# Three layers of pairwise products and a small tower: sums leave in 64-byte pieces, the outputs leave as one row, and the tail's work is laid out anew

## The chip, the core and the metric

The kernel runs on one core of one Trainium2 chip. The metric is the device time of one execution in microseconds (us). A core has TensorE (PE in the rows; PEld is its weight load), VectorE (DVE), ScalarE (ACT), GpSimd (POOL) and SyncE (SP), which run side by side, each through its own instructions in order, and wait for each other by semaphores. 16 DMA engines move data between the chip's memory (HBM) and the core's.

## What is computed

For each of 512 samples 16 rows of 256 numbers are gathered from 16 tables. Three layers multiply every pair of rows, weigh the 256 products with a matrix for 16 outputs, add a bias, cut at zero and sum over the 256 columns. From the second layer on, one side of the pairs is the sums of the layer before. The three sets of sums and 16 dense numbers go through a tower 64 -> 512 -> 256 -> 1.

```python
e = jnp.stack([tbl_f[ids[:, f]] for f in range(16)], axis=1)      # 512 x 16 x 256
xk = e
for i in range(3):
    z = einsum('bfe,bge->bfge', e, xk).reshape(B, 256, 256)
    z = relu(einsum('bcl,oc->bol', swapaxes(z, 1, 2), Ws[i]) + bs[i][None, :, None])
    z = sum(z, axis=-1)                                           # 512 x 16
    outs.append(z)
    xk = broadcast_to(z[:, :, None], (B, 16, 256))
h = concatenate(outs + [dense_ctx], axis=1)                       # 512 x 64
h = maximum(h @ W_top1 + b_top1, 0)
h = maximum(h @ W_top2 + b_top2, 0)
y = h @ W_top3                                                    # 512 x 1
```

## The kernel before

**Tiles and passes.** The samples go through in 16 passes of 32. A pass n gathers four tiles of 128 rows by indirect DMAs that GpSimd issues (L362, into `X`), TensorE transposes them (L707, into `T`), ScalarE copies them to `XT` (L409), and VectorE and GpSimd make the products of pairs (L344, into `PR`), each a part of the rows. TensorE contracts them with the first layer's weights (L735, into `Y`), and ScalarE cuts at zero and sums (L436) into `zz`. The second and third layers run one and two passes behind, as stages: VectorE multiplies the sums with a mask (L593, `zx`), TensorE spreads them over the rows (L757, `ZB`), VectorE multiplies them with `U` (L609, `prod`), and ScalarE sums (L448). In the last stages VectorE and GpSimd take a part of these sums.

**Queues.** GpSimd's order is: products of pass n, then the four gathers of pass n + 2. TensorE's pass n holds: contraction of one half of pass n - 1, the spread, the transposes of pass n + 1, a piece of the tower, the contraction of the other half. VectorE's first products of a pass wait for the contraction of two passes back.

**The tower.** It works on four chunks of 128 samples. For chunks 0 and 1 it runs inside the loop. Chunks 2 (`LAST - 1`) and 3 (`LAST`) run in the tail, behind the last pass. SP carries the sums to the tower's input `H` by way of HBM: L311 stores the sums of a chunk and layer as rows, waits until they have landed, and L314 loads them into `H`. There are nine such pairs. In `zz` the last index holds four sums of layer 0 and behind them four of layer 1, so that one partition's sums for a chunk and layer are four pieces of 16 bytes; in `z2` (layer 2) they are 64 bytes in one. The last chunk's later sums don't go this way: TensorE selects them (L767) and ScalarE copies them to `H` (L471).

**The tail.** TensorE: first layer of chunk 2 (L774), spread of the last stage (L757), second layer of chunk 2 (L781), the bias product of chunk 3 (L877), selections (L767), first layer of chunk 3 (L774), its second layer turned round (L889, into `last_psum`), the output of chunk 2 (L788). ScalarE reads chunk 2's second layer (L466) and output (L476); VectorE weighs and sums chunk 3's second layer to one value per partition, `y_last` (L695). SP then stores `y_sb` (384 values of chunks 0 to 2, one row; L327) and `y_last` (128 partitions, 4 bytes each; L329), and the program ends when both have landed.

Of the kernel before, what the change touches and what calls it, by code (L numbers as in the profile page):

```python
# [84 lines left out]
def build(nc, table, ids, vocab, ident, mask_g, spread, sel, w0, w1l, w2l, b0row, bias,  # L85
          w1, w2, b2, w3, b2row, w3row, dense, out):
    ctx = ExitStack()
    with ctx:
# [15 lines left out]
        XT = sb("XT", [P, NV, NQ, NC, HC])  # L104
        PR = sb("PR", [P, 2, NQ, NC, GB, COLS])
        U = sb("U", [P, (NS + 2) * 2 * SB * F])
        zz = sb("zz", [P, NS + 1, 2 * SB])
        z2 = sb("z2", [P, NU, SB])
        zx = sb("zx", [P, 2 * SB, F])
        prod = sb("prod", [P, NPR, 2 * SB, F, F])  # L110
# [76 lines left out]
        h_ready = sem("h_ready")  # L187
        h1_ready = sem("h1_ready")
        h1_dve = sem("h1_dve")
        last_done = sem("last_done")  # L190
        h2_ready = sem("h2_ready")
        y_done = sem("y_done")
# [44 lines left out]

        def sum_to(half):
            s, l = half
            return zz[:, s + 1, SB:2 * SB] if l == 0 else z2[:, s - 1, :]  # L240

        def sums_of(k):

            n0, n1 = PC * k, PC * (k + 1)
            return zz[:, n0:n1, 0:SB], zz[:, n0 + 1:n1 + 1, SB:2 * SB], z2[:, n0:n1, :]

        def stage_u(s):
            return U[:, s * P:(s + 1) * P].rearrange("q (b f) -> q b f", f=F)
# [23 lines left out]
            return YD[:, P + PW * c:P + PW * (c + 1)] if k < FLOW else T_bank[1][0][:, PW * c:PW * (c + 1)]  # L272

        def output_psum(k):
            return YD[0:1, 3 * P:4 * P] if k < FLOW else T_bank[0][1][0:1, 2 * P:3 * P]

        def selected_psum(k, l):

# [13 lines left out]
        @block.sync  # L292
        def _(sp):
            sp.dma_start(ids_sb[:], ids).then_inc(ids_in, 16)
            sp.dma_start(ident_sb[:], ident).then_inc(ident_in, 16)
            sp.dma_start(bias_sb[:], bias).then_inc(bias_in, 16)
            for tile, src in ((w1l_sb, w1l), (w2l_sb, w2l), (w0_sb, w0), (mask_g_sb, mask_g),
                              (b0row_sb, b0row)):
                sp.dma_start(tile[:], src).then_inc(consts_in, 16)
            sp.wait_ge(xt_ready, 1)  # L300
            sp.dma_start(spread_sb[:], spread).then_inc(spread_in, 16)
            sp.wait_ge(xt_ready, 2 * NQ)
            for tile, src in ((sel_sb, sel), (w1_sb, w1), (w2_sb, w2), (b2_sb, b2), (w3_sb, w3),
                              (b2row_sb, b2row), (w3row_sb, w3row)):
                sp.dma_start(tile[:], src).then_inc(weights_in, 16)
            sp.dma_start(H[ROWS:KROWS, :], dense).then_inc(dense_in, 16)
            sp.wait_ge(zeroed, 1)

            def to_rows(k, l, landed):

                sp.dma_start(rows[k, l].rearrange("p (n b) -> p n b", b=SB), sums_of(k)[l])\  # L311
                    .then_inc(sums_out[k], 16)
                sp.wait_ge(sums_out[k], 16 * (l + 1))
                sp.dma_start(H[TR * l:TR * l + F, PW * k:PW * (k + 1)].rearrange("q (g i) -> q g i", g=P // F),  # L314
                             rows[k, l].rearrange("(g q) i -> q g i", q=F)).then_inc(landed, 16)

            for k in range(NK):
                sp.wait_ge(z0_ready, 2 * PC * (k + 1))
                to_rows(k, 0, h_in if k < LAST else h_last_in)
                if k < LAST:  # L320
                    wait_sums(sp, (PC * (k + 1) - 1, 0))
                    to_rows(k, 1, h_in)
                if k < FLOW:
                    wait_sums(sp, (PC * (k + 1), 1))
                    to_rows(k, 2, h_in)
            sp.wait_ge(y_done, LAST)
            sp.dma_start(out[:, 0:PW * LAST], y_sb[:, 0:PW * LAST]).then_inc(stored, 16)  # L327
            sp.wait_ge(last_done, 1)
            sp.dma_start(out[:, PW * LAST:B].rearrange("x (n y) -> (x n) y", y=1), y_last[:]).then_inc(stored, 16)  # L329
            sp.wait_ge(stored, 32)  # L330

        def multiply(eng, pr, x0, x1, rect):

# [68 lines left out]
        def _(act):  # L402
# [28 lines left out]
            def sum_y(n, h):  # L431
                act.wait_ge(y_ready, 2 * n + h + 1)
                for b in range(CB):
                    y = Y[:, h, b * COLS:(b + 1) * COLS]
                    k = CB * h + b
                    last = act.activation(y, y, ACT.Relu, bias=bias2[:], scale=2.0,  # L436
                                          accum_out=zz[:, n, k:k + 1])
                last.then_inc(z0_ready, 1)

            def sum_prod(half, part=None):  # L440
# [92 lines left out]
            sum_prod((NU - 4, 1), [3])  # L533
            sum_y(NU - 1, 1)
            read_u(NU - 1, (1,))
            relu_prod((NU - 2, 1))
            read_selected(LAST - 1, 2)
            sum_prod((NU - 1, 0))
            read_hidden1(LAST - 1, 0)
            read_hidden1(LAST - 1, 1)  # L540
# [1 line left out]
            sum_prod((NU, 1))  # L542
            read_selected(LAST, 1)
            read_selected(LAST, 2)
            read_hidden2(LAST - 1, 0)
            for c in range(2):
                act.wait_ge(hidden1, 2 * LAST + 1)
                act.activation(h1_of(LAST, c), hidden1_psum(LAST, 0)[:, c, :], ACT.Relu).then_inc(h1_ready, 1)
            read_hidden2(LAST - 1, 1)
            read_output(LAST - 1)  # L550

        @block.vector
        def _(dve):
# [17 lines left out]
            dve.memset(minus_half[:], -0.5).then_inc(minus_half_ready, 1)  # L571
            dve.memset(ones[:], 1.0).then_inc(minus_half_ready, 1)
            dve.memset(H[0:ROWS, :], 0.0).then_inc(zeroed, 1)
            link(dve.memset(zz[:, 0, SB:2 * SB], 0.0))
            dve.wait_ge(bias_in, 16)
            dve.tensor_scalar(bias2[:], bias_sb[:, 0:1], 2.0, None, ALU.mult)\
                .then_inc(bias2_ready, 1)
# [5 lines left out]
            def spread_z(s, part=None):  # L583
                b0, b1 = piece_blocks(s, part)
                if s < NU and b0 < SB:
                    dve.wait_ge(z0_ready, 2 * s + (1 if b1 == CB else 2))
                if s >= 1 and b1 > SB:
                    wait_sums(dve, (s - 1, 0))
                wait(dve, zb_ready, s if part is None and s < NU else
                     max(piece(*p) for p, (c0, c1) in zip([(NU - 3, None)] + PIECES, [(0, 2 * SB)] + PIECE_BLOCKS)  # L590
                         if c0 < b1 and b0 < c1 and piece(*p) < piece(s, part)))
                nb = b1 - b0
                dve.tensor_tensor(  # L593
                    zx[:, b0:b1, :],
                    zz[:, s, b0:b1].rearrange("q (b x) -> q b x", x=1).broadcast_to([P, nb, F]),
                    (mask_g_sb[:] if (s, part) == (NU - 1, 0) else mask_g_ps).rearrange("q (x g) -> q x g", x=1).broadcast_to([P, nb, F]),
                    ALU.mult).then_inc(zx_ready, 1)

            def outer(s, ls, part=None):
                for half in STAGES:  # L600
# [86 lines left out]
            sum_fold((NU - 2, 1))  # L687
            sum_prod((NU, 1))
            dve.wait_ge(weights_in, 16 * 7)
            dve.wait_ge(hidden1, 2 * LAST + 2)  # L690
            for c in range(2):
                dve.tensor_scalar(h1_of(LAST, 2 + c), hidden1_psum(LAST, 1)[:, c, :], 0.0, None, ALU.max)\
# [6 lines left out]
        def _(pe):  # L699
# [169 lines left out]
            pe.wait_ge(u_read, NU)  # L869
            for half in range(2):  # L870
                first_hidden(LAST - 1, half)
            spread_rows(NU)
            pe.wait_ge(h1_ready, 2 * LAST)
            second_hidden(LAST - 1, 0)
# [6 lines left out]
            pe.wait_ge(h_ready, 3)  # L881
            for half in range(2):
                first_hidden(LAST, half)
            for q in range(HC1):
                if q < 2:
                    pe.wait_ge(h1_ready, 2 * LAST + 1 + q)
                else:
                    pe.wait_ge(h1_dve, q - 1)
                tile = pe.matmul(last_psum, h1_of(LAST, q), w2_sb[:, q, :], start=False, stop=q == HC1 - 1)  # L889
            tile.then_inc(hidden2, 1)  # L890
            pe.wait_ge(h2_ready, 2 * LAST)
            outputs(LAST - 1)


def layout(inputs):
# [59 lines left out]
```

## Time and profile before

| | before |
|---|---|
| median of 3 runs (lowest to highest) | 177.59 us (174.42 to 179.15) |
| profiled execution: time / span | 176.37 us / 174.6 us |
| mean granted TensorE clock | 0.957 |
| busy: TensorE, VectorE, ScalarE, GpSimd | 81%, 84%, 70%, 73% of the span |
| packets of the SP queue's DMAs | 7434 |

The span goes from the first to the last instruction of the profiled execution, the time lies 1.8 us above it. Busy shares are means over a start, a steady part (from about 45 to 140 us) and a tail, which have different limits, so the rows below are taken from single stretches. A granted clock of 1.00 is 2.4 GHz, 0.50 is 1.2 GHz.

### The profile page before, as it was taken

The page shows a single profiled execution, that of the slowest core. Times are in us where ns is not written, and L with a number is a line of the kernel's source. Part 1 is how long each engine was busy: PE and PEld are TensorE (multiplying, and loading weights), DVE is VectorE, ACT ScalarE, POOL GpSimd, SP SyncE. Part 2 cuts the span into 40 slices and gives each one's busy share as a digit, 9 for nine tenths or more (in the row PEclk, how much of TensorE's full clock was granted, in tenths as well). Part 3 has the DMA queues.
Part 4 walks back from the last instruction along what each step waited for, and adds up shares of the span by engine and source line. Part 5 has one row for each costly group of instructions (what it writes and reads, how often), then busy time and mean ns, then how long its engine had stood idle before and what let it go on. Part 6 is the DMA issues. An engine that isn't in the chain of part 4 may idle for free.

```text
span 174.6 us, 6389 instructions
## 1 busy us (share of the span) xinstructions
PE 142.3 (81%) x2672; PEld 97.4 (56%) x2672; DVE 146.1 (84%) x141; ACT 122.7 (70%) x429; POOL 127.4 (73%) x88
## 2 busy tenths in 40 slices
PE   1966999996967996989739998889999999959800
PEld 1953577564645554656427565557666664558600
DVE  3279999999999999999994699999999998794200
ACT  2043181869795999899945899997989899893300
POOL 1777749797979797979897879797979499840000
PEclk9998799999999999999996999999999999987995
DMA  2344471313132313131432122212222000000000
GB/s 61 93 112 111 139 228 50 113 37 92 34 94 36 90 32 92 36 96 34 69 58 77 47 63 65 66 60 60 62 66 58 2 4 2 4 6 0 4 0 0
DMA packets 10671, 10.26 MB, mean 59 GB/s; under 512 B 7446, under 2 KB 8344, under 8 KB 10650
## 3 DMA queue, kind: packets, MB, share of 16 engines
q0 software_dynamic: 3072, 8.39, 18.1%
q1 hardware_dynamic: 7434, 1.58, 4.4%
q8 instruction: 14, 0.23, 0.5%
q14 instruction: 7, 0.06, 0.1%
q10 hardware_dynamic: 144, 0.00, 0.0%
HBM read 9.89 MB, written 0.08 MB: 57 GB/s over the span
## 4 chain that ended last, share of the span: by engine, by line
PE 32%; POOL 18%; ACT 7%; DMA 6%; issue 5%; DVE 2%; DVEq 0%; POOLq 0%
PE Y L735 14%; POOL X L362 9%; POOL PR L344 9%; DMA X<-in_table,idx 3%; ACT prod L448 3%; PE YD L781 3%; PE T L707 2%; ACT Y L436 2%; PE T L781 2%; PE YD L720 2%; PE ZB L757 2%; DMA H<-sums_rows 2%; PE Y L741 1%; DVE PR L344 1%; PE T L889 1%
## 5 line engine op out<-in xcount | busy, mean ns | idle before, releaser
L344 DVE TENSOR_TENSOR PR<-T,XT 128x1024 f32<-128x1024 f32 (+5 forms) x70 | 102.1, 1505 | 8.0 <-ACT XT L409 4.6
L362 POOL DMA_INDIRECT X<-in_table,idx x64 | 61.6, 963 | 20.9 <-issue 14.4
L735 PE MATMUL Y<-PR,w_sb 128*32 128x272 f32 x1024 | 67.7, 403 | 7.6 <-DVE PR L344 7.0
L344 POOL TENSOR_TENSOR PR<-XT 128x2048 f32<-128x2048 f32 (+1 forms) x15 | 57.9, 3860 | 5.4 <-PE Y L741 3.2
L448 ACT ACTIVATE prod<-prod,bias_sb 128x256 f32<-128x256 f32 x114 | 56.3, 502 | 0.7 <-DVE prod L609 0.7
L735 PEld LDWEIGHTS Y<-PR,w_sb 128*32 128x32 f32 x1024 | 30.9, 112 | 30.8 <-issue 9.8
L609 DVE TENSOR_TENSOR prod<-U,ZB 128x2048 f32<-128x2048 f32 (+2 forms) x18 | 33.9, 1893 | 0.5 <-PE ZB L757 0.5
L409 ACT ACTIVATE XT<-T 128x1024 f32<-128x1024 f32 (+1 forms) x18 | 16.7, 927 | 21.0 <-PE T L707 11.2
L436 ACT ACTIVATE Y<-Y,bias 128x136 f32<-128x136 f32 x64 | 21.6, 337 | 10.2 <-PE Y L741 9.8
L707 PE MATMUL T<-ident_sb,X 128*128 128x128 f32 x128 | 21.0, 302 | 7.0 <-DMA X<-in_table,idx 7.0
L707 PEld LDWEIGHTS T<-ident_sb,X 128*128 128x128 f32 x128 | 17.6, 210 | 8.5 <-DMA X<-in_table,idx 8.3
L448 ACT ACTIVATION_READ_ACCUMULATOR prod<-prod,bias_sb 128x1 f32 x114 | 22.2, 195 | 0.0
L415 ACT ACTIVATE PR<-XT 128x1024 f32<-128x1024 f32 x16 | 16.9, 1055 | 0.1
L741 PEld LDWEIGHTS Y<-minus_half,b0row_sb 1*32 1x32 f32 x256 | 4.9, 103 | 14.2 <-issue 14.2
L436 ACT ACTIVATION_READ_ACCUMULATOR Y<-Y,bias 128x1 f32 x64 | 12.6, 198 | 0.0
L720 PE MATMUL YD<-XT,w1l_sb 128*32 128x64 f32 x512 | 10.8, 222 | 0.0
L720 PE MATMUL YD<-XT,w2l_sb 128*32 128x64 f32 x480 | 9.8, 220 | 0.0
L795 PE MATMUL ZB<-ident_sb 128*128 128x128 f32 x36 | 6.6, 361 | 3.7 <-DMA ident_sb<-in_ident 3.7
L720 PEld LDWEIGHTS YD<-XT,w1l_sb 128*32 128x32 f32 x512 | 8.2, 109 | 0.8
L741 PE MATMUL Y<-minus_half,b0row_sb 1*32 1x32 f32 x256 | 8.4, 202 | 0.0
L757 PE MATMUL ZB<-zx,spread_sb 128*128 128x128 f32 (+2 forms) x32 | 7.6, 321 | 0.9 <-DVE zx L593 0.6
L795 PEld LDWEIGHTS ZB<-ident_sb 128*128 128x128 f32 x36 | 6.2, 269 | 3.7 <-DMA ident_sb<-in_ident 3.7
(74 smaller groups left out, 95.3 us busy)
## 6 DMA issues: line engine op xcount, KB each, us to landing
X<-in_table,idx POOLq DMA_INDIRECT x64, 2.8
w_sb<-in_w SPq DMA_DIRECT2D x1, 512.0 KB
w_sb<-in_w SPq DMA_DIRECT2D x1, 226.0 KB
H<-sums_rows SPq DMA_DIRECT2D x9, 8.0 KB, 1.7
sel_sb<-in_sel SPq DMA_DIRECT2D x1, 128.0 KB
w3row_sb<-in_w3row SPq DMA_DIRECT2D x1, 128.0 KB
sums_rows<-zz SPq DMA_DIRECT2D x7, 8.0 KB, 3.8
ident_sb<-in_ident SPq DMA_DIRECT2D x1, 64.0 KB, 2.5
```

The costliest lines, as they stand in the source:

```text
L344: return eng.tensor_tensor(pr, x0.broadcast_to(shape), x1.broadcast_to(shape), ALU.mult)
L362: pool.indirect_dma_start(out=X[:, n % NV, g, :], out_offset=None, in_=table, in_offset=bass.IndirectOffsetOnAxis(ap=idx[:, NT * n + g:NT ...
L409: act.activation(x, t, ACT.Copy).then_inc(xt_ready, len(qs))
L415: act.activation(pr[:, :, PAIRS:COLS], x.rearrange("q (n f) -> q n f", f=F), ACT.Square, scale=ROOT_HALF).then_inc(squared, 1)
L436: last = act.activation(y, y, ACT.Relu, bias=bias2[:], scale=2.0, accum_out=zz[:, n, k:k + 1])
L448: last = act.activation(q, q, ACT.Relu, bias=bias_sb[:, l + 1:l + 2], accum_out=sum_to(half)[:, b:b + 1])
L609: dve.tensor_tensor(prod[:, s % NPR, b0:b1, :, :], stage_u(s)[:, b0:b1, :].rearrange("q b (f x) -> q b f x", x=1) .broadcast_to([P, nb, F, ...
L707: last = pe.transpose(T[:, v, h, c, :], X[:, v, 2 * h:2 * h + 2, :].rearrange("q g (e c) -> q c (g e)", c=NC) [:, c, :], ident_sb[:])
L720: last = pe.matmul(u_psum(n, l)[TR * j:TR * j + TR, :], (w1l_sb, w2l_sb)[l][:, c, :], XT[:, v, :, c, CB * F * j:CB * F * (j + 1)], start=c ...
L735: pe.matmul(Y[TR * j:TR * j + TR, h, 0:YC], w0_sb[:, c, :], PR[:, v, h, c, CB * j:CB * (j + 1), :].rearrange("q b s -> q (b s)"), start=c ...
L741: last = pe.matmul(out_d[:, :, PAIRS:COLS], b0row_sb[:], minus_half[:].rearrange("q (b f) -> q b f", b=CB), start=False, stop=True)
L795: pe.matmul(to, ident_sb[:], ident_sb[:], start=True, stop=True)
```

## The change

- `zz` gets the layer as an index ahead of the pass, so that four passes' sums of one layer lie side by side: 64 bytes per partition. The seven stores from `zz` go in 128 pieces of 64 bytes in place of 512 of 16.
- VectorE's mask product reads both layers of `zz` by one more dimension; where a stage holds a part of both layers it is split into two instructions.
- `y_last` is turned to a row by a product with the identity on TensorE; ScalarE copies the outputs of chunks 2 and 3 (256 values) to `y_sb` in one instruction, and one store takes the 512 values.
- The output of chunk 2 stands ahead of the last chunk's second layer on TensorE; VectorE reads chunk 2's second layer in place of ScalarE.
- Five products of the identity with itself (`keep_busy`; nobody reads what they write) stand between chunk 2's first layer and the last spread.
- ScalarE reads chunk 2's selected sums ahead of the relu of 1,024 columns (L457), not behind it.

```diff
-        zz = sb("zz", [P, NS + 1, 2 * SB])
+        zz = sb("zz", [P, 2, NS + 1, SB])
...
-            return zz[:, n0:n1, 0:SB], zz[:, n0 + 1:n1 + 1, SB:2 * SB], z2[:, n0:n1, :]
+            return zz[:, 0, n0:n1, :], zz[:, 1, n0 + 1:n1 + 1, :], z2[:, n0:n1, :]
...
-            return YD[0:1, 3 * P:4 * P] if k < FLOW else T_bank[0][1][0:1, 2 * P:3 * P]
+            return YD[0:1, 3 * P:4 * P] if k < FLOW else T_bank[0][1][0:1, P * k:P * (k + 1)]
...
             sp.wait_ge(y_done, LAST)
-            sp.dma_start(out[:, 0:PW * LAST], y_sb[:, 0:PW * LAST]).then_inc(stored, 16)
-            sp.wait_ge(last_done, 1)
-            sp.dma_start(out[:, PW * LAST:B].rearrange("x (n y) -> (x n) y", y=1), y_last[:]).then_inc(stored, 16)
-            sp.wait_ge(stored, 32)
+            sp.dma_start(out, y_sb[:]).then_inc(stored, 16)
+            sp.wait_ge(stored, 16)
...
             read_u(NU - 1, (1,))
+            read_selected(LAST - 1, 2)
             relu_prod((NU - 2, 1))
-            read_selected(LAST - 1, 2)
...
-            read_hidden2(LAST - 1, 0)
...
-            read_hidden2(LAST - 1, 1)
-            read_output(LAST - 1)
+            act.wait_ge(output, LAST + 1)
+            act.activation(y_sb[:, PW * (LAST - 1):B], T_bank[0][1][0:1, P * (LAST - 1):P * (LAST + 1)], ACT.Copy)\
+                .then_inc(y_done, 1)
...
+                if (b0, b1) == (0, 2 * SB):
+                    shape = [P, 2, SB, F]
+                    last = dve.tensor_tensor(
+                        zx.rearrange("q (l b) g -> q l b g", l=2),
+                        zz[:, :, s, :].rearrange("q l (b x) -> q l b x", x=1).broadcast_to(shape),
+                        mask.rearrange("q (x y g) -> q x y g", x=1, y=1).broadcast_to(shape), ALU.mult)
+                else:
+                    for l in range(2):
...
             dve.wait_ge(weights_in, 16 * 7)
+            dve.wait_ge(hidden2, 2 * LAST)
+            for c in range(HC2):
+                dve.tensor_scalar(h2[:, c, :], hidden2_psum(LAST - 1, c), b2_sb[:, c:c + 1], 0.0, ALU.add,
+                                  ALU.max).then_inc(h2_dve, 1)
             dve.wait_ge(hidden1, 2 * LAST + 2)
...
                 first_hidden(LAST - 1, half)
+            keep_busy(T_bank[1][0][:, 0:P], 5)
             spread_rows(NU)
...
                 first_hidden(LAST, half)
+            pe.wait_ge(h2_dve, HC2)
+            outputs(LAST - 1)
             for q in range(HC1):
...
-            pe.wait_ge(h2_ready, 2 * LAST)
-            outputs(LAST - 1)
+            pe.wait_ge(last_done, 1)
+            pe.matmul(output_psum(LAST), y_last[:], ident_sb[:], start=True, stop=True).then_inc(output, 1)
```

TensorE's queue before, from the last stage but one to chunk 2's second layer (a row is a line, an operation, its output and inputs, its shape and count):

```order
L757 MATMUL ZB<-zx,spread_sb 128x96
L774 MATMUL YD<-H,w_sb 128x128 x2
L774 MATMUL T<-H,w_sb 128x128 x2
L757 MATMUL T<-zx,spread_sb 128x64
L781 MATMUL T<-h,w_sb 128x128 x8
```

The same place in the changed kernel:

```order
L773 MATMUL ZB<-zx,spread_sb 128x96
L790 MATMUL YD<-H,w_sb 128x128 x2
L790 MATMUL T<-H,w_sb 128x128 x2
L811 MATMUL T<-ident_sb 128x128 x5
L773 MATMUL T<-zx,spread_sb 128x64
L797 MATMUL T<-h,w_sb 128x128 x8
```

The five fillers (L811) stand between chunk 2's first layer and the last spread; the rest is the same with other line numbers.

TensorE's last rows before, from the selections of chunk 3 on:

```order
L767 MATMUL Y<-zz,sel_sb 32x16 x8
L767 MATMUL Y<-z,sel_sb 32x16 x8
L774 MATMUL Y<-H,w_sb 128x128 x2
L774 MATMUL YD<-H,w_sb 128x128 x2
L889 MATMUL T<-w_sb,h 128x256 x4
L788 MATMUL T<-h,w_sb 1x128 x2
```

And in the changed kernel:

```order
L783 MATMUL Y<-zz,sel_sb 32x16 x8
L783 MATMUL Y<-z,sel_sb 32x16 x8
L790 MATMUL Y<-H,w_sb 128x128 x2
L790 MATMUL YD<-H,w_sb 128x128 x2
L804 MATMUL T<-h,w_sb 1x128 x2
L908 MATMUL T<-w_sb,h 128x256 x4
L911 MATMUL T<-ident_sb,y_last 1x128
```

Chunk 2's output (L788, now L804) has moved ahead of chunk 3's second layer (L889, now L908), and the product that turns `y_last` (L911) stands last.

SP's last DMAs before, with the shape of what is moved:

```order
L311 DMA sums_rows<-zz 512x1x4
L314 DMA H<-sums_rows 16x8x16
L311 DMA sums_rows<-zz 512x1x4
L314 DMA H<-sums_rows 16x8x16
L327 DMA out<-y_sb 1x384
L329 DMA out<-y_last 128x1
```

And in the changed kernel:

```order
L313 DMA sums_rows<-zz 128x16
L316 DMA H<-sums_rows 16x8x16
L313 DMA sums_rows<-zz 128x16
L316 DMA H<-sums_rows 16x8x16
L329 DMA out<-y_sb 1x512
```

The stores from `zz` have 128 pieces of 16 values where they had 512 of 4, and of the two stores to `out` one is left.

## Rows read from the trace of the kernel before

**Rows 1.** SP's DMA issues at the end: start us, us, engine, line, operation
```profile
165.83 0.25 SPq L327 DMA_DIRECT2D out<-y_sb  x1
166.12 0.36 SPq L329 DMA_DIRECT2D out<-y_last  x1
```
**Rows 2.** Waits of SP's queue: who, for whom, us in total, times, longest
```profile
SPq L88 <- DMA out<-y_last: 7.7, 1, 7.7
```
**Rows 3.** Window: length, busy us (instructions) by engine, clock, DMA share, GB/s
```profile
168.00:174.60 6.60, 0.00 (x0) 0.00 (x0) 0.00 (x0) 0.00 (x0) 0.00 (x0) 0.64 0.00 0
```
**Rows 4.** DMA issues by line: count, KB each, median us from issue to landing
```profile
H<-sums_rows SPq DMA_DIRECT2D x9, 8.0 KB, 1.7
...
sums_rows<-zz SPq DMA_DIRECT2D x7, 8.0 KB, 3.8
...
sums_rows<-z SPq DMA_DIRECT2D x2, 8.0 KB, 1.4
```
**Rows 5.** The gathers' line (L362): landing over its 64 DMAs
```profile
DMA to landing us min/median/max: 2.7/2.8/5.6
```
**Rows 6.** Timeline of TensorE: start us, us, instruction [idle before <-releaser]
```profile
55.91 0.75 PE L707 MATMUL T<-ident_sb,X 128*128 128x128 f32 x4 [0.97 <-DMA X<-in_table,idx]
...
91.51 1.13 PE L707 MATMUL T<-ident_sb,X 128*128 128x128 f32 x4 [2.83 <-DMA X<-in_table,idx]
```
**Rows 7.** Chain that ended last, 84 to 100 us: start us, us, what
```profile
85.66 5.81 DMA X<-in_table,idx
```
**Rows 8.** SP's DMA issues, two of the seven stores from `zz`
```profile
50.17 0.58 SPq L311 DMA_DIRECT2D sums_rows<-zz  x1
...
84.38 0.52 SPq L311 DMA_DIRECT2D sums_rows<-zz  x1
```
**Rows 9.** Timeline of VectorE, behind the late gather
```profile
96.77 2.29 DVE L344 TENSOR_TENSOR PR<-T,XT 128x2048 f32<-128x2048 f32 x1 [3.36 <-PE Y L741]
```
**Rows 10.** Timeline of GpSimd: its waits for TensorE, and the last gather
```profile
96.81 3.72 POOL L344 TENSOR_TENSOR PR<-XT 128x2048 f32<-128x2048 f32 x1 [0.58 <-PE Y L741]
...
130.51 0.95 POOL L362 DMA_INDIRECT X<-in_table,idx  x1 [0.30 <-issue]
...
138.80 3.73 POOL L344 TENSOR_TENSOR PR<-XT 128x2048 f32<-128x2048 f32 x1 [2.61 <-PE Y L741]
```
**Rows 11.** Windows around the clock's fall, columns as in rows 3
```profile
154.00:155.00 1.00, 0.58 (x6) 0.39 (x4) 1.00 (x2) 1.00 (x5) 0.92 (x2) 1.00 0.00 0
155.00:156.00 1.00, 0.23 (x2) 0.23 (x2) 0.76 (x3) 0.98 (x4) 0.21 (x1) 1.00 0.00 0
157.00:158.00 1.00, 1.00 (x6) 1.00 (x6) 1.00 (x2) 0.31 (x3) 0.00 (x0) 0.50 0.01 1
```
**Rows 12.** Chain that ended last, 125 to 166 us
```profile
127.08 1.10 PE YD L781 x8
...
156.20 3.64 PE T L781 x16
...
164.97 0.54 PE T L788 x4
...
165.54 0.27 ACT y_sb L476
```
**Rows 13.** Timeline of VectorE in the tail
```profile
163.17 0.49 DVE L692 TENSOR_SCALAR h<-YD 128x128 f32<-128x128 f32 x2 [4.16 <-PE YD L774]
165.01 0.42 DVE L695 SCALAR_TENSOR_TENSOR weighted<-T,w3row_sb 128x256 f32<-128x256 f32 x1 [1.35 <-PE T L889]
```
**Rows 14.** Groups of instructions by form: count | busy us, mean ns | idle before
```profile
L795 PE MATMUL Y<-ident_sb 128*128 128x128 f32 x14 | 1.8, 283 | 0.0
```
**Rows 15.** Timeline of TensorE: the last transposes (PE, L707)
```profile
134.24 1.13 PE L707 MATMUL T<-ident_sb,X 128*128 128x128 f32 x8
```
**Rows 16.** Groups by form: the mask products of VectorE
```profile
L593 DVE TENSOR_TENSOR zx<-zz,ZB 128x128 f32<-128x128 f32 x13 | 3.6, 279 | 0.8 <-ACT prod L448 0.6 <-issue 0.2
```

More of the change, by code:

```diff
@@ L189, in build @@
         h1_dve = sem("h1_dve")
+        h2_dve = sem("h2_dve")
         last_done = sem("last_done")
@@ L239, in sum_to @@
             s, l = half
-            return zz[:, s + 1, SB:2 * SB] if l == 0 else z2[:, s - 1, :]
+            return zz[:, 1, s + 1, :] if l == 0 else z2[:, s - 1, :]
         def sums_of(k):
             n0, n1 = PC * k, PC * (k + 1)
-            return zz[:, n0:n1, 0:SB], zz[:, n0 + 1:n1 + 1, SB:2 * SB], z2[:, n0:n1, :]
+            return zz[:, 0, n0:n1, :], zz[:, 1, n0 + 1:n1 + 1, :], z2[:, n0:n1, :]
         def stage_u(s):
@@ L436, in sum_y @@
                     last = act.activation(y, y, ACT.Relu, bias=bias2[:], scale=2.0,
-                                          accum_out=zz[:, n, k:k + 1])
+                                          accum_out=zz[:, 0, n, k:k + 1])
                 last.then_inc(z0_ready, 1)
@@ L573, in _ @@
             dve.memset(H[0:ROWS, :], 0.0).then_inc(zeroed, 1)
-            link(dve.memset(zz[:, 0, SB:2 * SB], 0.0))
+            link(dve.memset(zz[:, 1, 0, :], 0.0))
             dve.wait_ge(bias_in, 16)
@@ L591, in spread_z @@
                          if c0 < b1 and b0 < c1 and piece(*p) < piece(s, part)))
[L592 to L597, printed above, removed]
+                mask = mask_g_sb[:] if (s, part) == (NU - 1, 0) else mask_g_ps
+                if (b0, b1) == (0, 2 * SB):
[6 more added lines that the diff above has]
+                    for l in range(2):
+                        c0, c1 = max(b0, SB * l), min(b1, SB * (l + 1))
+                        if c0 < c1:
+                            last = dve.tensor_tensor(
+                                zx[:, c0:c1, :],
+                                zz[:, l, s, c0 - SB * l:c1 - SB * l].rearrange("q (b x) -> q b x", x=1)
+                                .broadcast_to([P, c1 - c0, F]),
+                                mask.rearrange("q (x g) -> q x g", x=1).broadcast_to([P, c1 - c0, F]),
+                                ALU.mult)
+                last.then_inc(zx_ready, 1)
             def outer(s, ls, part=None):
```

## The prediction

> **What bounds the kernel now.** I read the end first, because most of the change stands there. The list of DMA issues shows the last store, `out<-y_last`, issued at 166.12 us [rows 1]; the waits of the SP queue show that the end of the program then waits 7.7 us for it [rows 2]; and in the windows from 168.0 to 174.6 us no engine works and no DMA engine moves anything [rows 3]. So 166.12 + 0.36 + 7.7 = 174.2 us, and 0.4 us of closing work makes the span of 174.6 us. The last 6.6 us, 3.8% of the span, are one completion that is waited for, not data that move.
>
> What sort of store completes so late? The DMA list has three prices for 8 KB or less [rows 4]: sums stored from `zz` (512 pieces of 16 bytes) land 3.8 us after issue, the same 8 KB stored from `z2` (128 pieces of 64 bytes) 1.4 us after, so the piece and not the amount sets the price. `y_last` goes in 128 pieces of 4 bytes and takes about 8.1 us. Above the 1.4 us that is 2.4 us at four pieces per 64 bytes and 6.7 us at sixteen: it grows with the pieces, if not in proportion.
>
> Then the middle. A gather of table rows lands 2.8 us after issue in the median, 5.6 at most [rows 5]. Twice TensorE waited for one in the steady part, 0.97 us at 55.91 and 2.83 us at 91.51 [rows 6]; the last gather ahead of the second took 5.81 us [rows 7]. Each time a store from `zz` had been issued about 1 us ahead of that gather: at 50.17 and at 84.38 [rows 8]. At 55.91 nobody else noticed. At 91.51 the delay went through TensorE's order to VectorE, which stood 3.36 us [rows 9], and to GpSimd, 0.58 us [rows 10].
>
> Last the tail from 154 us, in the windows and the chain. TensorE is busy 0.58 and 0.23 us of two successive microseconds, then its granted clock goes from 1.00 to 0.50, that is from 2.4 to 1.2 GHz [rows 11], just as the third chunk's second layer starts: 16 passes take 3.64 us, where in the loop 8 of the same shape take 1.10 us [rows 12].
>
> **The change, part by part.** *One row, one store.* The four-byte store goes. Its path from the end of the last layer at 164.97 was 1.15 us to its issue, then 8.06 us to completion. Now VectorE's weighted sum runs as before (from 165.01, 0.42 us with its accumulator read inside or just behind [rows 13]), ending near 165.45; TensorE turns the column with one product of two passes, about 0.27 us, half of the four passes of L788, and ScalarE copies 256 values, between 0.27 us (128 values [rows 12]) and twice that; I take 0.37. That is ready near 166.12, where the store was issued before: +0.03 us. SP's issue of a row costs 0.25 us [rows 1]. For the landing of the 2 KB row the nearest row is the 64-byte store, 1.4 us [rows 4]; above, nothing in the trace excludes the 8.06 us of the store that goes, if the completion was slow because it is the program's last. I take 1.4, because the data stopped moving long before [rows 3] and small pieces alone separate 1.4 from 3.8. Gain: 8.06 - 1.4 = 6.66 us; bounds 0 and 6.7.
>
> The Trainium skill, "DMA: Bandwidth & Descriptors" (Anatomy of one DMA), gives about 2.0 us of fixed cost per DMA, most of it the write receipt. The trace has 1.4 us for a 64-byte-piece store, so the trace is used; by that page's figure the gain would be 6.1 us, an estimate.
>
> *Third chunk's output earlier.* Its four passes stood behind the last layer and beside VectorE's weighted sum. They now stand ahead of the last layer, on the path: 0.54 us lost [rows 12]; bounds 0.27 and 0.54. Its second-layer read moves to VectorE, two instructions. Those of L692, alike in size, take 0.49 us together, and VectorE is idle 4.16 us ahead of 163.17 [rows 13], so they are hidden; without that cover 0.5 us. If the second layer came late, the last layer on TensorE would stand behind them, and VectorE and the store behind that; there are some 3 us in hand.
>
> *Five fillers.* 14 passes of this product take 1.8 us [rows 14], so ten take 1.3 us. They stand behind the third chunk's first layer, where TensorE is idle 0.42 + 0.77 = 1.19 us of 154 to 156 [rows 11]; ScalarE's read of the selected sums now stands ahead of its 1,024-column relu, so TensorE also gets there sooner. I take nothing for their time; without that earlier start 0.1 us. With them TensorE is busy nearly through, and if the clock stays at 2.4 GHz, the second layer takes 2 x 1.10 = 2.20 us in place of 3.64: 1.44 us gained. Bounds 0 (clock falls all the same) and 1.44. What is late next: the select products need the last sums, which VectorE had by 163.17 - 4.16 = 159.0 us, and TensorE would be free at 158.4 plus the bias product, so little more is to be had there.
>
> *Sums in 64-byte pieces.* Seven stores go from 16-byte to 64-byte pieces. SP itself waits less, and nobody waits for SP there. The gain is the gather that no longer comes late. VectorE's stall bounds it at 3.36 us, and it is 0 if the late gather has another cause. GpSimd is nearly as full as VectorE and was held up only 0.58 us, so the 3.36 us can't all be kept. I read what is left at the last pass: GpSimd waits 2.61 us at 138.80 for TensorE's contraction of the pass before [rows 10], which stands behind the last transposes, 134.24 to 135.37 [rows 15]. Their last gather is issued at 130.51, would be issued 0.58 us earlier, and lands 2.8 us later, at 132.7; the second four transposes then end half a 1.13 us group later, at 133.3 instead of 135.4. I take 2.1 us.
>
> *The sums' new layout.* Thirteen selections of 128 columns keep one instruction, now with one more dimension; one of 96 columns becomes two, at most another 0.28 us [rows 16]. I take 0.1.
>
> Sum: 6.66 - 0.03 - 0.54 + 1.44 + 2.1 - 0.1 = 9.5 us. The span becomes 174.6 - 9.5 = 165.1 us; the profiled execution took 176.37, 1.8 us above its span, so **166.8 us**. The median shown, 177.59, lies 1.2 us above the profiled execution, and the three runs reach from 174.42 to 179.15.
>
> **The rivals.** *The gathers still come late.* The only two late gathers stand beside stores from `zz`, but most stores from `zz` hurt nobody, and two are few; 64-byte pieces are still 128 writes. Then 2.1 us are not gained: 168.9 us. The Trainium skill, same page (Specifications), puts the line at 512 bytes, below which a DMA reads, modifies and writes: by that rule 64-byte pieces stay on the slow side and this rival is the outcome. The landings of 1.4 against 3.8 us speak for a line lower down; no run here shows stores of 512 bytes.
>
> *The clock falls all the same.* The fillers end before the last selection arrives, and some idle time stays ahead of the second layer. Then 1.44 us are not gained: 168.3 us; with late gathers as well, 170.4 us.
>
> *The end is slow because it is the end.* No other store is the program's last, so nothing in this trace shows a quick one. Then the 6.66 us stay: 173.5 us.
>
> *Slower: the layout makes every selection dear.* The new operand of four dimensions runs thirteen times on VectorE, which is nearly full; 0.279 us each [rows 16]. Twice that costs 3.6 us and leaves the kernel faster; above 0.279 + 9.5/13 = 1.0 us each it would be slower than before, e.g. at 1.3 us 13.3 us are lost and it takes 180.1 us. VectorE's products with as many dimensions show nothing of the kind (2.29 us for 2,048 columns [rows 9], no more per column than the selection).
>
> **How the numbers follow.** Forecast 0.45; gathers late 0.22; clock falls 0.13; both 0.07; slow end 0.10; slower 0.03. The predicted time is that of the forecast. The range of 8 in 10 takes in the first four. Below, the gather's full bound of 3.36 us gives 165.5, and 1.2 us, the distance of the profiled execution from the median, gives 164.3. Above, 170.4 + 1.2 is 171.6. A measurement of this kernel tells about 2% from no change, some 3.5 us. The first four cases are faster by more (0.87); of the slow end, 1.6% to 2.3% under the two times of before, I count 0.02 as faster and 0.08 as the same; slower 0.03.
>
> **What would show it.** The wait at the end for the store falls from 7.7 to about 1.2 us; if it stays above 4, the price of pieces is not the cause and the prediction fails most. The second layer at L797 takes near 2.2 us, with 1.00 granted from 154 us on. No gather lands later than about 3.5 us, TensorE's wait of 2.83 us and VectorE's of 3.36 us are gone. The stores from `zz` land near 1.4 us. The four passes of the third output stand ahead of the last layer and cost some 0.5 us. VectorE's selections stay near 0.28 us. A stall of a gather at some other place, or a new wait of ScalarE for the selected sums near 152 us, would also make it wrong.

## The result, and the profile after

The changed kernel takes 166.76 us (median of 10 runs, 166.54 to 167.15); the kernel before, 176.98 us (10 runs, 174.42 to 180.25). The ratio is 0.948, with a 95% interval of 0.945 to 0.952; it compares only runs within 1.5% of the fastest of their kernel, so it shows less than the medians do (0.942). The spread has changed as much as the time: 5.8 us before, 0.6 us after. The profiled execution of the changed kernel has a span of 164.4 us, 10.2 us less than the 174.6 us of before.

The end of it, against [rows 1 to 4]. SP's last issue in the changed kernel's timeline:

```profile
162.84 0.26 SPq L329 DMA_DIRECT2D out<-y_sb  x1
```

SP's wait for it (us in total, times, longest):

```profile
SPq L88 <- DMA out<-y_sb: 0.9, 1, 0.9
```

The two kinds of sums in its list of DMA issues, the last number being the us to landing:

```profile
sums_rows<-zz SPq DMA_DIRECT2D x7, 8.0 KB, 2.3
...
sums_rows<-z SPq DMA_DIRECT2D x2, 8.0 KB, 1.4
```

The one row lands 0.26 + 0.9 = 1.16 us after its issue, where the column took 0.36 + 7.7 = 8.06 us. The sums from `zz` land in 2.3 us in place of 3.8, later than those from `z2`, though both now go in 128 pieces of 64 bytes.

The middle, against [rows 6, 9, 10]. All waits of TensorE for a gather between 40 and 140 us, from the timeline, with the idle time and what ended it in brackets:

```profile
88.79 0.75 PE L723 MATMUL T<-ident_sb,X 128*128 128x128 f32 x4 [0.42 <-DMA X<-in_table,idx]
...
97.68 0.75 PE L723 MATMUL T<-ident_sb,X 128*128 128x128 f32 x4 [0.77 <-DMA X<-in_table,idx]
...
114.91 0.75 PE L723 MATMUL T<-ident_sb,X 128*128 128x128 f32 x4 [0.21 <-DMA X<-in_table,idx]
...
123.71 0.75 PE L723 MATMUL T<-ident_sb,X 128*128 128x128 f32 x4 [0.83 <-DMA X<-in_table,idx]
...
132.38 0.75 PE L723 MATMUL T<-ident_sb,X 128*128 128x128 f32 x4 [0.53 <-DMA X<-in_table,idx]
```

The longest idle time of VectorE near the place where it stood before, from its timeline:

```profile
95.53 0.29 DVE L595 TENSOR_TENSOR zx<-zz,ZB 128x128 f32<-128x128 f32 x1 [0.23 <-issue]
```

GpSimd's products there, and its last ones:

```profile
95.80 3.72 POOL L344 TENSOR_TENSOR PR<-XT 128x2048 f32<-128x2048 f32 x1
...
136.30 7.41 POOL L344 TENSOR_TENSOR PR<-XT 128x2048 f32<-128x2048 f32 x2 [1.10 <-PE Y L757]
```

No wait for a gather reaches 1 us, and the stalls of 3.36 us on VectorE and 0.58 us on GpSimd are gone. GpSimd's last products begin at 136.30 in place of 138.80, and wait 1.10 us for TensorE's contraction where they waited 2.61 us.

The tail, against [rows 11 to 13]. Windows ahead of chunk 2's second layer (columns as in rows 3):

```profile
152.00:153.00 1.00, 0.32 (x3) 0.13 (x2) 0.71 (x2) 1.00 (x5) 0.92 (x2) 1.00 0.05 4
153.00:154.00 1.00, 0.65 (x4) 0.52 (x5) 0.93 (x4) 0.98 (x4) 0.23 (x1) 1.00 0.04 4
154.00:155.00 1.00, 1.00 (x11) 1.00 (x11) 1.00 (x3) 0.70 (x4) 0.00 (x0) 1.00 0.00 0
```

The chain of work that ended last, in the tail:

```profile
153.78 2.04 PE T L797 x16
...
159.05 0.53 PE T L804 x4
159.57 1.94 PE T L908 x8
...
161.53 0.42 DVE weighted L711
...
162.02 0.39 PE T L911 x2
...
162.44 0.37 ACT y_sb L549
```

The clock stays at 1.00, and chunk 2's second layer (L797) takes 2.04 us, not 3.64. The four passes of its output (L804) are on the path with 0.53 us. VectorE's two new reads (L704) run from 156.51 to 157.12, ahead of its idle time of 1.97 us, so they cost nothing:

```profile
156.51 0.61 DVE L704 TENSOR_SCALAR h<-T,b_sb 128x128 f32<-128x128 f32 x2
159.08 0.49 DVE L708 TENSOR_SCALAR h<-YD 128x128 f32<-128x128 f32 x2 [1.97 <-PE YD L790]
```

The two profiled executions differ by 10.2 us: 0.5 us of start (GpSimd's pass of the steady part began at 43.25 and now at 42.78, which nothing in the change explains: over all profiles of the study it began between 42.78 and 43.68), 2.0 us more until GpSimd's last products, 1.6 us second layer, 6.9 us landing, less 0.5 us for the moved output, 0.2 us between the last layer and the issue (1.33 us against 1.15) and 0.1 us of small change.

### The profile page after: what moved, and what is told of

Same layout as the page of the kernel before. It is cut to its first block, busy times and chain, and to the rows that moved or that the text cites. A ratio compares the mean times of both kernels' runs of the same rounds, so it can differ in the third digit from the quotient of the medians.

```text
span 164.4 us, 6413 instructions
## 1 busy us (share of the span) xinstructions
PE 140.6 (86%) x2684; PEld 97.3 (59%) x2684; DVE 146.7 (89%) x144; ACT 122.8 (75%) x427; POOL 127.4 (77%) x88
## 4 chain that ended last, share of the span: by engine, by line
POOL 43%; PE 28%; issue 11%; DMA 9%; ACT 7%; DVE 1%; POOLq 0%; DVEq 0%
POOL X L362 27%; POOL PR L344 16%; PE Y L751 12%; DMA X<-in_table,idx 7%; PE T L723 2%; ACT prod L448 2%; PE YD L736 2%; ACT XT L409 2%; ACT Y L436 1%; PE T L797 1%; DMA vocab_sb<-in_vocab 1%; PE ZB L773 1%; PE Y L757 1%; PE T L908 1%; PE YD L797 1%
## 5 line engine op out<-in xcount | busy, mean ns | idle before, releaser
L362 POOL DMA_INDIRECT X<-in_table,idx x64 | 61.7, 964 | 21.0 <-issue 16.1
L751 PE MATMUL Y<-PR,w_sb 128*32 128x272 f32 x1024 | 65.9, 396 | 8.8 <-DVE PR L344 8.4
L723 PE MATMUL T<-ident_sb,X 128*128 128x128 f32 x128 | 21.6, 306 | 5.6 <-DMA X<-in_table,idx 5.6
L723 PEld LDWEIGHTS T<-ident_sb,X 128*128 128x128 f32 x128 | 18.2, 212 | 7.4 <-DMA X<-in_table,idx 7.2
L811 PE MATMUL ZB<-ident_sb 128*128 128x128 f32 x36 | 7.6, 399 | 3.5 <-DMA ident_sb<-in_ident 3.5
L811 PEld LDWEIGHTS ZB<-ident_sb 128*128 128x128 f32 x36 | 7.3, 311 | 3.5 <-DMA ident_sb<-in_ident 3.5
```

What stands on the lines that cost most here:

```text
L362: pool.indirect_dma_start(out=X[:, n % NV, g, :], out_offset=None, in_=table, in_offset=bass.IndirectOffsetOnAxis(ap=idx[:, NT * n + g:NT ...
L723: last = pe.transpose(T[:, v, h, c, :], X[:, v, 2 * h:2 * h + 2, :].rearrange("q g (e c) -> q c (g e)", c=NC) [:, c, :], ident_sb[:])
L751: pe.matmul(Y[TR * j:TR * j + TR, h, 0:YC], w0_sb[:, c, :], PR[:, v, h, c, CB * j:CB * (j + 1), :].rearrange("q b s -> q (b s)"), start=c ...
L811: pe.matmul(to, ident_sb[:], ident_sb[:], start=True, stop=True)
```

## The experiments

**The kernel before, profiled once more.** No edit.

> The kernel before once more, for a second profile. If the late gather and the fall of the clock in the tail belong to the kernel, both are seen again: a gather that lands 4.9 us or more behind its issue near a store from zz, and chunk 2's second layer at 3.6 us. If they come by chance, one or the other is missing or stands at another place, and the time differs from 176.4 us by as much.

This execution took 173.62 us, not 176.37, and has neither of the two long stalls. Its longer waits of TensorE for a gather, in the timeline:

```profile
91.20 0.75 PE L707 MATMUL T<-ident_sb,X 128*128 128x128 f32 x4 [1.36 <-DMA X<-in_table,idx]
...
125.92 0.75 PE L707 MATMUL T<-ident_sb,X 128*128 128x128 f32 x4 [0.99 <-DMA X<-in_table,idx]
```

And the second layer in its chain:

```profile
155.59 2.05 PE T L781 x16
```

So the length of the late gather and the fall of the clock differ from execution to execution. The prediction had read both off one of them. The idle time ahead of this second layer was the same, though (TensorE waits 1.18 us for the last spread in both). What both share in the middle is one place: a gather is late, by more or less, behind the store from `zz` at 84 to 86 us. The second place changes (55.91 us in the first, 125.92 in this one). The end is the same in both: 7.1 us of waiting here, 7.7 there.

**The sums' pieces.** Done alone: the kernel before with the new layout of `zz` and of the instructions that read it, run twice.

```diff
-        zz = sb("zz", [P, NS + 1, 2 * SB])
+        zz = sb("zz", [P, 2, NS + 1, SB])
```


> The kernel before with one part of the change: the new layout of zz, so that its seven stores go in 64-byte pieces; end, tail and fillers as before. If the 16-byte pieces delay the gathers: the stores from zz land in 1.7 to 2.6 us as in the changed kernel, no gather in the steady part lands later than about 3.5 us, VectorE's stall of 3.36 us is gone and the time falls by about 2.1 us against the kernel before (ratio near 0.988, near 175 us); if the spread of the runs before (174.4 to 180.3 us) comes from such collisions, it shrinks too. If the late gather had another cause: ratio 0.997 to 1.003, and stalls of the same kind at other places.

> The kernel before with the sums in 64-byte pieces once more, for the clock in its tail: it has no fillers, and gave 171.7 to 173.3 us, 4.1 us under the kernel before, where undoing the pieces in the changed kernel cost 1.5 us. If the 4.1 us hold a fall of the clock that this kernel is spared: all executions again within 2 us and chunk 2's second layer near 2.05 us. If the eight executions were lucky: some reach 174 us or more, and the gain in the median comes down to about 2 us.

The first time 172.2 us (8 runs, 171.72 to 173.25) beside 176.34 us for the kernel before, ratio 0.993 (0.987 to 0.998); the second time 173.46 us (5 runs, 171.79 to 177.67) beside 175.12, ratio 0.985 (0.974 to 0.995). Undone in the changed kernel:

```diff
-        zz = sb("zz", [P, 2, NS + 1, SB])
+        zz = sb("zz", [P, NS + 1, 2 * SB])
```


> The changed kernel with zz laid out as before, so that the sums leave in 512 pieces of 16 bytes; all else as changed. If the pieces delay the gathers: stores from zz land near 3.8 us, at least one gather that is issued within 1 us behind such a store lands 2 us late or more, and the time rises by about 2 us, to near 169 us, with a wider spread of the runs. If not: 166.5 to 167.2 us as in the changed kernel, and gathers near 2.8 us.

168.26 us (4 runs, 167.81 to 169.26), 1.5 us above the changed kernel. The changed kernel was timed in the first session only, and this holds for every trial below that undoes a part: the median of the kernel before moved from 176.98 us there to 176.34, 175.69 and 175.12 in the later ones, so that a difference of a microsecond needs the profiles beside it. TensorE's two waits for a gather in its timeline:

```profile
90.71 0.75 PE L711 MATMUL T<-ident_sb,X 128*128 128x128 f32 x4 [0.81 <-DMA X<-in_table,idx]
...
125.79 0.75 PE L711 MATMUL T<-ident_sb,X 128*128 128x128 f32 x4 [1.37 <-DMA X<-in_table,idx]
```

The gather behind the second of them, in the chain that ended last:

```profile
121.64 4.11 DMA X<-in_table,idx
```

GpSimd's last products, in its timeline:

```profile
138.06 7.42 POOL L344 TENSOR_TENSOR PR<-XT 128x2048 f32<-128x2048 f32 x2 [2.05 <-PE Y L745]
```

A store from `zz` was issued at 120.02 us. The gather from 121.64 takes 4.11 us, where those from 94.83 and 129.51 in the changed kernel's chain take 2.81 and 2.82: 1.3 us late, not the 2 us that I expected. TensorE waits for it, its contraction comes later by as much, and GpSimd's last products wait 2.05 us for that contraction in place of 1.10.

Taken over all profiles of the study: with 16-byte pieces the longest wait of TensorE for a gather in the steady part was 2.83, 1.36, 1.37 and 1.30 us (the kernel before twice, this one, and the one with fillers alone, below). With 64-byte pieces it was 0.95 us or less in all ten. GpSimd's wait ahead of its last products was 2.61, 2.08, 2.05 and 2.31 us with 16-byte pieces, and 1.06 to 1.10 us in all ten with 64-byte pieces. From GpSimd's products at 43 us to its last ones it took 95.55, 94.51, 94.60 and 94.75 us against 93.46 to 93.59 us. So the pieces do lengthen these waits, and by these spans they cost 0.9 to 2.1 us, the largest in the execution from which the prediction was read.

The times are less sharp: 1.5 us in the medians when undone, 4.1 and 1.7 us done alone, with the first of these two beside a session of the kernel before in which it reached 180.9 us. By their ratios the two trials done alone give 1.3 and 2.7 us (intervals of 0.3 to 2.3 and 0.9 to 4.5). That all executions of the first trial lay within 1.5 us was luck: two of the second took 177.6 us, from another cause that the next experiments show. How a store holds up a gather inside the DMA engines was not tried.

**The fillers and the clock.** Undone in the changed kernel, and undone together with ScalarE's new order:

```diff
-            keep_busy(T_bank[1][0][:, 0:P], 5)
```


> The changed kernel without the five fillers. If the fillers hold the clock: the granted clock falls to 0.50 near 154 us, the 16 passes of chunk 2's second layer take about 3.6 us in place of 2.04, and the time rises by 1.5 to 1.6 us, to near 168.3 us. If the earlier read of the selected sums, which moves chunk 2's first layer forward, is enough, or the fall before was a matter of chance: clock 1.00 through the tail and 166.5 to 167.2 us.

```diff
-            read_selected(LAST - 1, 2)
             relu_prod((NU - 2, 1))
+            read_selected(LAST - 1, 2)
...
-            keep_busy(T_bank[1][0][:, 0:P], 5)
```


> The changed kernel without the fillers and with ScalarE's read of the selected sums back behind the relu, so that chunk 2's first layer ends about 1 us later and TensorE's idle time ahead of the last spread is some 1.2 us and not 2.5. If it is that idle time that brings the clock down (without fillers it was 2.5 us long, and the runs reached from 167.9 to 172.3 us): runs nearer together than those, most of them within 1 us of the changed kernel's 166.8, second layer near 2.04 us. If the fillers themselves are needed: again 168 to 172 us.

Without fillers 169.39 us (4 runs, 167.92 to 172.25), with the old order as well 167.71 us (4 runs, 166.65 to 170.12). Windows of the first, ahead of its second layer:

```profile
152.00:153.00 1.00, 0.00 (x0) 0.00 (x0) 1.00 (x2) 1.00 (x5) 0.92 (x2) 1.00 0.00 0
153.00:154.00 1.00, 0.31 (x2) 0.31 (x2) 0.64 (x3) 0.98 (x5) 0.56 (x1) 0.94 0.09 8
154.00:155.00 1.00, 1.00 (x6) 0.93 (x6) 1.00 (x5) 1.00 (x5) 0.00 (x0) 0.50 0.00 0
```

That layer in its chain:

```profile
154.24 3.43 PE T L797 x16
```

The chain of the second kernel (old order) in the tail:

```profile
154.46 3.67 PE T L797 x16
...
161.35 0.84 PE T L804 x4
162.19 3.27 PE T L907 x8
```

TensorE stands idle through 152 to 153 us, and then the clock drops to 0.50. In the second kernel it drops twice, and that execution, 170.12 us, is the longest of its four; the shortest, 166.65 us, had a clock of 1.00 throughout its span. The clock falls with either order of ScalarE, though with four runs of each the difference between 169.4 and 167.7 us says little.

The fillers do not close the gap ahead of the second layer. The last spread, for which TensorE waits there, in the kernel before:

```profile
155.77 0.43 PE L757 MATMUL T<-zx,spread_sb 128*128 128x64 f32 x2 [1.18 <-DVE zx L593]
```

And in the changed kernel:

```profile
153.35 0.43 PE L773 MATMUL T<-zx,spread_sb 128*128 128x64 f32 x2 [1.03 <-DVE zx L603]
```

ScalarE's earlier read has moved chunk 2's first layer forward, the fillers run from 151.04 to 152.32, and 1.03 us of idle time are left. Without fillers this gap is 1.18 us in five profiles, of which three show the fall and two do not, and 2.14 us in the sixth, which shows it. With them it is 1.03 to 1.09 us in seven profiles and nothing in one, and the second layer runs at 1.00 in all eight. So a gap of about 1 us decides nothing by itself. The other gap, 0.74 us ahead of chunk 2's first layer in the kernel before, is gone in the changed kernel. That the fall stays away with the fillers is shown; by which of these differences was not tried.

Done alone, in the kernel before:

```diff
                 first_hidden(LAST - 1, half)
+            keep_busy(T_bank[1][0][:, 0:P], 5)
             spread_rows(NU)
```


> The kernel before with the five fillers alone. As the prediction has it, the clock then holds in the tail and the time falls by 1.4 us against the kernel before (ratio near 0.992). If the clock falls in the tail of the kernel before only now and then (with the sums in 64-byte pieces alone the second layer took 2.04 us without any filler): no change in the median, at most fewer long runs. The wide spread of the kernel before (172.9 to 180.9 us) stays if it is made by the 16-byte pieces and goes if it is made by the clock.

174.54 us (10 runs, 173.58 to 175.55) beside 175.69 us (17 runs, 173.89 to 178.79) for the kernel before: 1.2 us less in the median, with a ratio of 0.997 (0.993 to 1.002), which can't be told from no change, and a spread of 2.0 us in place of 4.9. That fits a gain of this form: the fillers leave an execution as it is in which the clock would have held, and keep the clock up in the others; but only one execution of this kernel was profiled. What a fall can cost is seen in the profiled execution of the kernel before with 64-byte sums, the second time. Windows of its tail:

```profile
153.00:154.00 1.00, 0.15 (x1) 0.15 (x1) 0.72 (x3) 0.98 (x5) 0.30 (x1) 0.50 0.09 8
...
160.00:162.00 2.00, 1.55 (x23) 1.47 (x20) 0.00 (x0) 0.90 (x3) 0.00 (x0) 0.50 0.00 0
...
164.00:166.00 2.00, 2.00 (x6) 1.64 (x5) 0.00 (x0) 0.00 (x0) 0.00 (x0) 0.50 0.00 0
```

Two of its layers in the chain:

```profile
154.54 3.52 PE T L793 x16
...
163.33 3.36 PE T L901 x8
```

Here the clock stayed at 1.2 GHz through the last layer too, and the execution took 177.6 us where the shortest of the same kernel took 171.79. From the second layer's start to the end this profile takes 21.3 us, that of the first trial 16.0 us: 5.2 us more, of which 0.3 us is a longer landing. Over all profiles: with fillers the second layer took 2.04 or 2.05 us in eight of eight; without them 3.4 to 3.7 us in four of six, and 2.04 or 2.05 us in two.

**The store at the end.** Undone in the changed kernel (the row is made and its last quarter not stored):

```diff
-            sp.dma_start(out, y_sb[:]).then_inc(stored, 16)
-            sp.wait_ge(stored, 16)
+            sp.dma_start(out[:, 0:PW * LAST], y_sb[:, 0:PW * LAST]).then_inc(stored, 16)
+            sp.wait_ge(last_done, 1)
+            sp.dma_start(out[:, PW * LAST:B].rearrange("x (n y) -> (x n) y", y=1), y_last[:]).then_inc(stored, 16)
+            sp.wait_ge(stored, 32)
```


> The changed kernel with the two stores of before at its end: 384 values as a row, then the column y_last in 128 pieces of 4 bytes (the turned row is still made and not stored). If the price lies in the 4-byte pieces: the wait at the end is near 7.7 us again in place of 0.9, and the time is some 6.5 to 7 us above the changed kernel, 173 to 174 us. If the long end came from something that the other parts of the change removed: below 169 us. If the spread of the runs before comes from this landing, it is back here.

173.0 us (10 runs, 172.28 to 174.62), 6.2 us above the changed kernel, with a spread of 2.3 us where the changed kernel has 0.6. SP's wait in its profiled execution:

```profile
SPq L88 <- DMA out<-y_last: 6.9, 1, 6.9
```

Though this kernel has the fillers, its clock fell in the last layer, which took 3.22 us in the chain: the five fillers stand ahead of the second layer, and do not guard the whole tail.

Then three kernels that store the same 512 values from one partition, held with gaps so that the store goes in pieces; `y` is 1, 4 and 16 values (ScalarE's copies into the row take the same shape).

```diff
-        y_sb = sb("y_sb", [1, B])
+        y_wide = sb("y_wide", [1, B // y, 2 * y])
+        y_sb = y_wide[:, :, 0:y]
...
-            sp.dma_start(out, y_sb[:]).then_inc(stored, 16)
+            sp.dma_start(out.rearrange("x (n y) -> x n y", y=y), y_sb, allow_slow_non_contiguous=True).then_inc(stored, 16)
```


> The changed kernel with the row of 512 outputs held with a gap behind each value, so that the one store moves 512 pieces of 4 bytes out of one partition. If the price lies in 4-byte pieces that share 64 bytes of HBM, sixteen to a line as in the store of the column: a wait at the end near 6.9 us, as the column had with 128 pieces. If it goes by the number of pieces: four times the column's, some 25 us. If it lay in the column's 128 partitions: 0.9 us as in the changed kernel.

> The same with gaps behind each four values: 128 pieces of 16 bytes, the column's number at four times its size. If pieces per 64 bytes set the price: 0.9 us and the 2.4 us by which 16-byte sums land later than 64-byte ones, 2.5 to 3.5 us. If the number of pieces sets it: 6.9 us, as the column. If the partitions: 0.9 us.

> The same with gaps behind each sixteen values: 32 pieces of 64 bytes. If pieces that fill their 64 bytes are free of the extra price: 0.9 to 1.2 us at the end, and the time of the changed kernel. If any piece below 512 bytes pays, as the Trainium skill, DMA: Bandwidth & Descriptors (Specifications), has its line: clearly above 1.2 us, between the 16-byte pieces and the whole row.

SP's wait at the end with pieces of 4 bytes:

```profile
SPq L88 <- DMA out<-y_wide: 5.6, 1, 5.6
```

Of 16 bytes:

```profile
SPq L88 <- DMA out<-y_wide: 1.8, 1, 1.8
```

Of 64 bytes:

```profile
SPq L88 <- DMA out<-y_wide: 1.2, 1, 1.2
```

(171.95, 167.96 and 167.19 us, one run each.) From one partition the wait falls as the pieces grow: 5.6 us at 4 bytes, 1.8 at 16, 1.2 at 64, 0.9 for the whole row. But in this series the pieces also get fewer (512, 128, 32, 1), and an estimate of 9 ns for each piece on top of 0.9 us would fit it nearly as well (5.6, 2.1 and 1.2 us). The column does not fit that: its 128 pieces of 4 bytes, from 128 partitions, wait 6.9 to 7.7 us, more than 512 from one partition. Nor is it the 128 partitions alone: from as many, 512 pieces of 16 bytes land in 3.8 us [rows 4], the column's 128 of 4 bytes in 8.06. So small pieces are dear, and dearer still from 128 partitions; how size, number and partitions share the price stays open. My numbers for 16 bytes were too high (2.5 to 3.5 us).

The Trainium skill, "DMA: Bandwidth & Descriptors" (Specifications), puts the line for read-modify-write at 512 bytes. Here the step from the row to 64-byte pieces is 0.3 us of waiting, and that from 16 to 4 bytes is 3.8 us, so most of the price arises far below that line.

**Chunk 2's output behind the last layer again.**

```diff
-            pe.wait_ge(h2_dve, HC2)
-            outputs(LAST - 1)
             for q in range(HC1):
...
+            pe.wait_ge(h2_dve, HC2)
+            outputs(LAST - 1)
             pe.wait_ge(last_done, 1)
```


> The changed kernel with one edit: chunk 2's output (four passes, 0.53 us) goes back behind the last chunk's second layer, where TensorE waits 0.47 us for VectorE's weighted sum anyway. If that wait covers it: the last layer begins 0.5 us sooner, the turning product at most 0.1 us later behind it, and the time falls by 0.4 us, to near 166.3 us. If the second layer's end is set by ScalarE's and VectorE's reads of its inputs and not by TensorE's order: no change, or up to 0.1 us more.

166.1 us (6 runs, 165.75 to 166.72), 0.66 us under the changed kernel's median; its ratio to the kernel before, 0.951 (0.947 to 0.955), was taken in another session and does not tell the two apart. The profile does: from the last selection's start to SP's issue it takes 162.83 - 153.60 = 9.23 us, the changed kernel 162.84 - 153.07 = 9.77 us. Its chain:

```profile
153.60 0.23 DVE zx L603
...
159.57 1.91 PE T L906 x8
161.49 0.53 PE T L804 x4
162.01 0.39 PE T L911 x2
```

The four passes run while VectorE makes its weighted sum, and the turning product follows them at once. By these profiles one of the change's own steps costs half a microsecond and brings nothing.

## Why the prediction came out as it did

The time was forecast at 166.8 us and is 166.76. So close a match is luck: its steps were not all right, and two of its terms stood for something else than I took them for.

- *One row, one store*: forecast 6.66 us, measured 6.9 in the profile and 6.2 when undone. The rival of the slow end is refuted, by the changed kernel's 0.9 us and by the same program's 6.9 us with the column. That small pieces are the reason is shown by the series and the column together, with the share of size, number and partitions open. The landing was taken as 1.4 us and is 1.16. The 2.0 us that the prediction quotes from the Trainium skill, "DMA: Bandwidth & Descriptors" (Anatomy of one DMA), stand there for DMAs that GpSimd issues. The path to the issue was to grow by 0.03 us and grew by 0.18.
- *Chunk 2's output*: forecast 0.54 us lost, 0.53 in the chain, 0.54 won back by the last experiment.
- *Fillers*: forecast 1.44 us; 1.6 us between the two profiles. Two steps failed. The prediction took the fall of the clock as something that happens in every execution, and read "then its granted clock goes from 1.00 to 0.50" as a rule. It happens in some, costs 1.4 to about 5 us there and nothing in the others. And "With them TensorE is busy nearly through" did not come true: 1.03 us of idle time stay ahead of the last spread, where there were 1.18. The rival "The clock falls all the same" had that right, yet the clock did not fall in the second layer. That fillers keep it up there is borne out, eight of eight profiles against two of six; the way that the prediction gave for it is not. In the medians the fillers are worth 1.2 us done alone, which the interval can't tell from nothing, and 1.0 to 2.6 us undone, across sessions.
- *Sums in 64-byte pieces*: forecast 2.1 us; 2.0 us between the two profiles, 0.9 to 2.1 us over all of them. The rival, that the gathers still come late, is refuted by the longest waits, 1.30 us or more against 0.95 or less, and by GpSimd's wait ahead of its last products, 2.05 us or more against 1.10 or less. The place was right: the 2.1 us were read at those last products. The size was that of one execution, with a stall of 0.58 us on GpSimd and 3.36 us on VectorE that the second profile does not have (VectorE stood 0.51 us there); in the three other profiles with 16-byte pieces it is 0.9 to 1.3 us. And [rows 5], quoted as the longest landing, belongs to the gathers of the start, between 20 and 30 us; the late gather's 5.81 us is in [rows 7] alone.
- *The landing of the sums* was to come "near 1.4 us", and the list has 2.3 us. That step missed. TensorE's one wait for the tower's input in the changed kernel, 0.70 us at 109.90 us, is behind a store from `z2` and not from `zz` (so was that of before, 1.43 us at 114.14, which the prediction's "nobody waits for SP there" passes over). So it cost nothing; why sums from `zz` land later than those from `z2` with the same pieces stays open.
- *The layout*: forecast 0.1 us; the thirteen selections take 277 to 289 ns (before, 279 in the mean), so the rival that ends slower fell away, and the pair that replaced the 96-column one shows as some 0.1 us in the tail.

Between the two profiled executions the gain was 10.2 us and not 9.5, half a microsecond of it a start that nothing in the change explains. From the second profile of before, 173.62 us, the same reasoning would have found no clock to win, some 1.0 us at GpSimd's last products and a landing of 7.46 us to replace: a gain of some 6.4 us, and a time near 167.2 us, an estimate. So the time of the changed kernel hardly depended on the execution that was read; how much the change gains did.

## What to carry to other kernels

Look at the last store: when nothing moves and the program still waits for it, see how small its pieces are, and turn a column of single values into a row before it leaves. A stall or a fall of the clock in one profile is an event, not a price; where the runs of a kernel spread over several per cent, a second profile tells what belongs to every execution and what to some. Work that is put into TensorE's idle time pays in those executions in which the clock would have fallen, and has to be judged over many of them.

## What the runs showed of the hardware that I had not expected

A completion can come 7 us after the data have stopped moving (in the kernel before the last DMA record ends by 167.2 us, the wait at 174.2 us), and this depends on the pieces: 0.9, 1.2, 1.8 and 5.6 us of waiting for the same 2 KB as one row and in pieces of 64, 16 and 4 bytes. Fewer, equally small pieces were not quicker: 128 pieces of 4 bytes from 128 partitions waited 6.9 to 7.7 us, 512 from one partition 5.6 us. And a clock that has fallen stayed at 1.2 GHz for the rest of one tail, from 153 to 166 us, with TensorE busy for most of that time, while in other executions it came back within 4 us. Three of the falls came during or just behind a gap of 1.18 us ahead of the last spread, and with the same gap the clock stayed at 2.4 GHz in two other executions.
